# A graph layer and a mixing branch on one core: where ScalarE's square of the mixing outputs stands in a slot

**Profiler page.** One profiled execution on the slowest core, in us unless ns is written; L12 is line 12 of the kernel. 1 busy time (PEld: TensorE's weight loads), 2 busy tenths in 40 slices (PEclk: granted clock), 3 DMA queues, 4 the chain that ended last, 5 costly groups with the idle time before them and its releaser, 6 DMA issues.

```text
span 2910.9 us, 35251 instructions
## 1 busy us (share of the span) xinstructions
PE 2211.4 (76%) x9037; PEld 1591.1 (55%) x9037; DVE 1510.5 (52%) x3581; ACT 1597.5 (55%) x3867; POOL 1526.8 (52%) x1591
## 2 busy tenths in 40 slices
PE   2377678787878787878767847778788888778699
PEld 1254356565656565656544535555555555556378
DVE  8899945555555555555513852344444444445611
ACT  5220077666666666666752655565655665565422
POOL 0000276555565556655773067777777777776000
PEclk9687688999999999999988778899999998899799
DMA  7110033333233233333335144444444444443322
GB/s 183 36 53 0 26 112 100 92 93 93 82 102 94 85 91 98 101 94 87 105 107 132 54 145 118 127 133 132 132 126 130 130 130 127 125 138 109 78 75 61
DMA packets 132041, 293.68 MB, mean 101 GB/s; under 512 B 31098, under 2 KB 76506, under 8 KB 128975
## 3 DMA queue, kind: packets, MB, share of 16 engines
q0 software_dynamic: 75584, 208.18, 24.6%
q1 hardware_dynamic: 17266, 44.84, 5.7%
q10 hardware_dynamic: 39000, 38.41, 4.4%
HBM read 259.31 MB, written 32.00 MB: 100 GB/s over the span
## 4 chain that ended last, share of the span: by engine, by line
PE 32%; POOL 26%; DVE 23%; issue 11%; ACT 5%; DMA 1%; DVEq 0%; ACTq 0%; SPq 0%; POOLq 0%
POOL whole L674 26%; PE ps L1234 9%; PE ps L1253 8%; DVE whole L1954 5%; DVE arena_a L1565 3%; PE ps L1483 3%; PE ps L1270 3%; DVE arena_a L1566 3%; PE ps L1322 2%; PE ps L1251 1%; DVE whole L1958 1%; ACT whole L816 1%; ACT whole L828 1%; ACT whole L823 1%; PE ps L1388 1%
## 5 line engine op out<-in xcount | busy, mean ns | idle before, releaser
L674 POOL DMA_INDIRECT whole<-table,arena_a x1568 | 1517.7, 968 | 912.5 <-issue 462.9
L1234 PE MATMUL ps<-whole 128*125 x3968 | 999.7, 404 | 260.1 <-SPq L572 99.4
L1234 PEld LDWEIGHTS ps<-whole 128*125 128x125 f32 x3968 | 773.2, 199 | 445.8 <-issue 322.7
L1900 DVE TENSOR_TENSOR whole<-ps,whole 125x257 f32 (+1 forms) x496 | 210.3, 424 | 1037.7 <-PE ps L1234 1012.4
L789 ACT ACTIVATE arena_b<-iota_row,arena_a 128x125 f32<-128x125 f32 (+1 forms) x1496 | 458.9, 387 | 80.2 <-PE ps L1234 37.1
L791 ACT ACTIVATE whole<-arena_b,ones 128x1000 f32<-128x1000 f32 (+1 forms) x248 | 279.9, 1128 | 8.1
L1253 PE MATMUL ps<-arena_b,whole 128*125 128x384 f32 x400 | 225.8, 704 | 0.0
L780 ACT ACTIVATE arena_b<-iota_row,arena_a 128x125 bf16<-128x125 f32 x488 | 153.5, 387 | 33.3 <-issue 23.0
L1251 PE MATMUL ps<-arena_b,ones 3*125 3x384 bf16 x100 | 46.4, 464 | 164.9 <-ACTq L829 164.9
L816 ACT ACTIVATE whole<-whole 125x512 f32<-125x512 f32 x50 | 31.6, 631 | 251.2 <-DVE whole L1958 251.2
L1954 DVE RECIPROCAL whole<-whole 125x512 f32<-125x512 f32 x50 | 167.7, 3353 | 1.7
(11 more groups left out here) (438 smaller groups left out, 3157.9 us busy)
## 6 DMA issues: line engine op xcount, KB each, us to landing
whole<-table,arena_a POOLq DMA_INDIRECT x1568
table<-whole SPq DMA_DIRECT2D x9, 1120.0 KB
whole<-table ACTq DMA_DIRECT2D x50, 125.0 KB
mix_rows<-whole ACTq DMA_DIRECT2D x50, 125.0 KB
arena_a<-table ACTq DMA_DIRECT2D x50, 125.0 KB
arena_b<-in_x_dram ACTq DMA_DIRECT2D x50, 125.0 KB
arena_b<-mix_rows ACTq DMA_DIRECT2D x50, 125.0 KB
x_rows<-whole ACTq DMA_DIRECT2D x50, 125.0 KB
```

The costliest lines, as they stand in the source:

```text
L674: pool.indirect_dma_start(gat[:, GRP * slot + k, 0:D], None, table[l], bass.IndirectOffsetOnAxis(ap=s_dst[:, n:n + 1], axis=0)).then_inc(s ...
L1234: mm = pe.matmul(ps[0:PT, banks[at % len(banks)], 0:width], onehot[:, ROUND * (r % 2) + QS * k + n, :], gat[:, bass.ds(slots[QS * k + n], ...
L1900: dve.tensor_tensor(to, ps[0:PT, banks[at % len(banks)], 0:width].unsqueeze(1), to, ALU.add).then_inc(s("agg_added"), 1)
```

**Starting point.**

- median of 3 runs: 2906.38 us (2904.99 to 2909.01)
- span of the profiled execution: 2910.9 us
- time of the three timed executions, each: 2906.38, 2909.01, 2904.99 us
- TensorE matmul busy: 2211.4 us, 76%
- ScalarE busy: 1597.5 us, 55%
- VectorE busy: 1510.5 us, 52%
- GpSimd busy: 1526.8 us, 52%
- chain that ended last, by engine: PE 32%, POOL 26%, DVE 23%, issue 11%, ACT 5%

**Task.**

```python
xn = _layernorm(x)
x = x + gnn(xn, edge_index, ...) + mix(xn[None], ...)[0]
x = x + ffn(_layernorm(x)[None], ...)[0]

# gnn, per layer: h = (x + segment_sum(x[col], row) / deg) @ W.T + b; layer norm; silu
# mix, L = 1 row position per node:
h = relu(batchnorm(conv1d(logmap0(proj(x)), w_qkv, pad=2)))          # 256 -> 768 channels
t = logmap0(proj(proj(expmap0(h))))
s = conv1d(conv1d(t, w_dw, pad=2, groups=768), w_pw, groups=24)      # blocks of 32 channels
t2 = logmap0(proj(proj(expmap0(concatenate([t, s])))))               # 1536 channels
q, k, v = split(t2 by 32 channels); q, k = relu(q), relu(k)
out = einsum(einsum(v, k), q) / (sum(v) + 1e-15)                      # 512 channels
fx = proj(expmap0(conv1d(logmap0(proj(proj(expmap0(out)))), w_res) + b_res))
```

**Patch.** In ScalarE's `mix_slot` the block of slot 8 (the wait for `o_ready`, the square and the signal `on2_ready`) moves from between the blocks of slots 2 and 4 to behind the block of slot 6. The slots of a tile, the signals and the number of instructions stay as they were.

```diff
@@ ScalarE, mix_slot @@
                         if t + 2 < NM:
                             load_rows(t + 2)
-                    t = at_slot(i, 8)
-                    if t is not None:
-                        act.wait_ge(s("o_ready"), g(t) + 1)
-                        ao.link(act.activation(junk[:, 0:2 * D], o_ring[:, t % 2, :], ACT.Square, accum_out=c(t, 3)))
-                        act.sem_inc(s("on2_ready"), 1)
                     t = at_slot(i, 4)
                     if t is not None:
                         act.wait_ge(s("r_turned"), g(t) + 1)
                         if g(t) >= 1:
                             act.wait_ge(s("s_made"), g(t))
                         act.activation(rT[:, 0:4, :], ps[:, 2, 0:4 * PT]..., ACT.Copy).then_inc(s("rT_ready"), 1)
                         act.activation(rT[:, 4:6, :], ps[:, 0:2, CH3 // 2:CH3 // 2 + PT], ACT.Copy).then_inc(s("rT_ready"), 1)
                     t = at_slot(i, 6)
                     if t is not None:
                         act.wait_ge(s("s_made"), g(t) + 1)
                         ao.link(act.activation(cat[:, t % 3, CH3:]..., ps[0:PT, 0:2, 0:CH3 // 2], ACT.Copy))
                         act.sem_inc(s("s_kept"), 1)
                         ao.link(act.activation(junk[:, CH3:], cat[:, t % 3, CH3:], ACT.Square, accum_out=c(t, 1)))
                         act.sem_inc(s("norms2_ready"), 1)
+                    t = at_slot(i, 8)
+                    if t is not None:
+                        act.wait_ge(s("o_ready"), g(t) + 1)
+                        ao.link(act.activation(junk[:, 0:2 * D], o_ring[:, t % 2, :], ACT.Square, accum_out=c(t, 3)))
+                        act.sem_inc(s("on2_ready"), 1)
                     t = at_slot(i, 12)
```

**Predicted.** TensorE plus one hand-over from ScalarE was taken to set the 20.6 us mixing tile, with GpSimd the next limit. Waits of 164.9 us less 5 leave 160, less 2 for gathers: gain 158, 2748 us, range 2735 to 2790.

**Outcome.** Run time went down by 6.9%.

| | before | after |
|---|---|---|
| median | 2907.01 us (2904.99 to 2909.01) | 2707.75 us (2706.69 to 2708.35) |
| ratio, 95% interval | | 0.9311 (0.9297 to 0.9324) |
| span of the profiled execution | 2910.9 us | 2705.4 us |
| TensorE matmul busy | 2211.4 us | 2144.7 us |
| from the first projection to the last | 394.0 to 1389.2 us | 393.2 to 1174.6 us |

The change took 199 us away, 6.9%, where 158 us were forecast; the time lies under the range of 2735 to 2790 us. Layer 0 has 784 gathers (98 groups of eight); the 992 chunks that TensorE multiplies are products, and some of them read the same gathered chunk.

What follows compares the result with a forecast made beforehand.

Steps and rivals of the forecast that it cites:

- The hand-over: Mixing tiles: projection L1251 waits 3.50 us for ScalarE's copy behind the square; moved ahead, it follows the burst at about 906.9.
- the time of the copy: ScalarE in a mixing tile: three copies take about 1.7 us from 902.45, so the banks are empty at about 904.2.
- The price of the pause: Mixing, 50 tiles: L1251's waits of 164.9 us, less 5 us that stays as hand-over, leave 160 us.
- The tile then takes about 17.2 us: Mixing stretch: without the projection's wait, each tile falls from 20.6 us to about 17.2 us.
- the term of 2 us: GpSimd in mixing: gathers need 16.2 us a tile and fit barely; 2 us taken back where tiles need more than the mean.
- The rival of a slower kernel: Mixing: busier TensorE's clock falls from 0.9 to 0.74, tile 20.9 us, about 2921 us; slower by over 0.2% given 0.02.

**Why the forecast was right in its direction and too small.**

**Outcome.** The kernel went from 2907.0 to 2707.8 us, 199 us less (ratio 0.9311, 0.9297 to 0.9324). The main cause: TensorE no longer waits 3.5 us in every mixing tile for ScalarE's copy out of PSUM, and, since it no longer pauses, its clock no longer falls for the projection that follows. With one gather in eight left out, so that GpSimd no longer sets the pace, these two are worth 167 and 83 us, 250 together; GpSimd, which in the changed kernel issues its gathers without a wait and sets the pace, takes back about 50.

**The hand-over.** The forecast said that the projection into banks 0 and 1 waits only for ScalarE's copy out of them, that this copy was late because it stood behind a square which waits for VectorE, and that it would be done early once moved in front. This was right. The waits of the projection's first product (L1251) came to 154.4 us between 400 and 1330 us before and to 0.1 between 400 and 1200 after. That it is the last of ScalarE's three copies, and not the two ahead of it, is shown by the kernel in which the square stood between them: it still paused 2.6 to 2.7 us a tile and took 2844.2 us. Only the time of the copy was off, without harm. It was forecast to end 1.2 us behind the start of TensorE's burst and ended 3.3 us behind it (885.93 against 882.64), because ScalarE was still busy with aggregation work (L791, to 883.83) and the copies of other tiles; the burst ended 0.4 us later still.

**The price of the pause.** 160 us were put down: 164.9 less 5 for a hand-over. The pause alone came out at 167 us: with one gather in eight left out the two orders lie 250.2 us apart, and filling the pause with products that nobody reads gave 83.2 of them. This term was right within 7 us.

**The step that failed: "The tile then takes about 17.2 us".** The forecast subtracted the pause from the tile of 20.6 us and nothing else. It took the projection's duration as fixed, and left it at the 5.05 us that it had behind the pause. The granted clock of the kernel before is 1.00 in the burst ahead of the pause, 0.65 and 0.69 in the projection behind it, and 1.00 again after that. Without the pause it is 1.00 throughout the tile shown (0.99 over the mixing from 400 to 1200 us), the projection takes 3.48 us, and its large products (L1253) have a mean of 516 ns instead of 704. That the clock is the cause and not a companion is shown by a run: seven products that nobody reads, put into the pause with ScalarE's order untouched, brought the same products to 511 ns and the kernel from 2909.0 to 2832.6 us. The forecast did look at the clock, but only as a danger of a busier TensorE, from the digit of 9 that the page of the profile gives; a look at the granted clock in each part of one tile would have shown that the 9 was the mean of 1.00 and two-thirds, and that the low part lay behind the very wait that was to go.

The Trainium skill says the same, in TensorE: Matmul & The Clock Gate, section "HAM oscillation — how this bites in real kernels": work that comes behind an idle gap of TensorE begins at the throttled clock when the gap is long enough, and a loop that keeps TensorE fed is the cure. The trace agrees for the pause of 3.5 us (0.65 to 0.69 of full speed behind it) and for the filler (1.00). How long is long enough is not taken from there: in the run with pauses of 2.6 to 2.7 us the clock fell behind some of them.

**The size is confirmed from the other side.** With the new order and TensorE made to wait for the square, there is a pause of 1.7 us, the clock stays at 0.98 to 0.99, the tile is 17.1 us, and the kernel takes 2758.5 us: the forecast tile gives the forecast time (2748 us) to about 10 us. So the arithmetic from tile to kernel was sound, and the tile was wrong.

**The gathers.** The forecast put the issue of a tile's gathers at 16.2 us, which fitted into a tile of 17.2, and took back 2 us for them. They don't fit into TensorE's 15.3 us. In the changed kernel GpSimd was without a wait for slots between 400 and 1200 us (0.3 us, against 200.8 between 400 and 1330 before), at (611.1 + 189.2) / 621 = 1.29 us a gather; a tile took 15.9 us. Two small GpSimd instructions more in each group of gathers, which move no data from memory, cost the changed kernel 109 us and the old one 20. With one gather in eight left out the change was worth 250 us instead of 199. So the term of 2 us was really about 50: the condition of the sum, a tile of 17.2 us, had fallen. The forecast erred by 41 us only because this second miss covers more than half of the first, 83 us for the clock.

The Trainium skill's GPSIMD Engine Reference, section "8. Key points", calls GpSimd the only option for indirect transfers. No run here tried another engine for them, so no run here shows it.

**The rival of a slower kernel** was a granted clock that falls because TensorE is busier. No trace has it: the granted clock between 400 and 1200 us rose from 0.91 to 0.99.

**Open.** It stays open why the clock falls behind some pauses of 2.6 us and not behind others of the same length; in the run with such pauses the mean of the projection's large products was 618 ns, about midway between 516 and 705.

**What to carry to other kernels.**

Before a wait of TensorE is priced, read the granted clock on both sides of it: a pause can cost its own length and the slow work behind it too, here 3.4 and 1.6 us a tile. Where an engine's stream has a block that waits long for another engine and, behind it, a copy that frees a PSUM bank, put the copy in front if its inputs are ready; here the order in the stream, and not the amount of work, made the pause. Then price the next engine against the tile as it will be, not as it was: one that fits with 1 us to spare becomes the limit when the gain is larger than reckoned.

**What the runs showed of the hardware.**

- A pause of TensorE of 3.5 us in every tile left the projection behind it at a granted clock of 0.65 to 0.69; one of 2.6 us did so only in some tiles (means of the 384-column products: 705, 618 and 516 ns with 3.5, 2.6 and no pause); one of 1.7 us in few (532 ns, clock 0.98 to 0.99).
- Products that nobody reads can pay: about 3.2 us of them a tile, in the pause, made the kernel 2.65% faster (ratio 0.9735).
- GpSimd's gathers of 128 rows, with nothing to wait for, go out one in 1.29 us (984 ns busy and 0.30 us between two); 784 of them in layer 0 take 1009 us in the changed kernel (341.6 to 1350.7 us), with 2.4 us of waits for slots, so a shorter tile of the other engines would not shorten this stretch.
